# Placing the matmul operands of a four-stage transformer kernel at one offset modulo 512 bytes, and masking the attention scores first

## The chip, the cores and the metric

The kernel runs on one core of a Trainium2 chip. The metric is the device time of one execution in microseconds (us), the median of three runs. TensorE does the matmuls; VectorE (DVE), ScalarE (ACT) and GpSimd (POOL) prepare operands and take results; SyncE (SP) starts the loads.

## The reference

The input is `x`, 2 sequences of 512 tokens with 512 features, all float32. Four blocks follow, each `x = x + block(layernorm(x))`:

```python
# attention: 32 query heads, 8 key/value heads of 128, rotary q and k
scores = einsum('bhtd,bhsd->bhts', q, k) / sqrt(128)
scores = where(tril(ones((512, 512))), scores, -inf)
out = (softmax(scores) @ v) @ wo
# feed-forward, twice: (silu(x @ Wg.T) * (x @ Wu.T)) @ Wd.T, 512 -> 1376 -> 512
# mixer: in_proj (512 -> 18560), conv of 4 taps + silu, state-space scan over
# 128 heads of 64 with a state of 128, gate, group norm, out_proj (8192 -> 512)
```

## The kernel before, in words

**Products.** Every large matrix is split into a high and a low float32r half, and `product` (L89) makes one product of three matmuls: low weights by high data (L91), high by low (L92), high by high (L93). The first operand of `matmul` is the stationary one (128 by 128, loaded ahead of the matmul), the second is the moving one (up to 512 columns); a row of the trace names the moving operand first. `start=True` opens an accumulation in PSUM, and later matmuls add to it.

**Stages.** `program` (L1772) runs them one after another: load, layernorm, `attention` (a loop over the 8 key/value heads), layernorm, `feed_forward`, layernorm, `mixer_tables` and `mixer` (8 groups, each once per sequence: 16 half-groups), layernorm, `feed_forward`, store. Each stage has one instruction stream for each engine, written out by hand, and the engines meet at semaphores only.

**Attention.** A list of items in `attention` (L213) sets the order on every engine: K, V and Q project (12 matmuls of 512 columns: four products), X transposes V, S makes the scores of one query head, T and U transpose the probabilities, O multiplies them by V, W is the output projection (12 matmuls of 512 columns). An S item (L421 to L435) has one step for each block of 128 query rows, in the order `ROW_ORDER = [3, 2, 0, 1]`, so over 512, 384, 128 and 256 keys. Three PSUM banks hold the scores: row block 3 in bank 0, blocks 2 and 0 in bank 1, block 1 in bank 2. Each step is a product and, at its end, a bf16 matmul (L434) of an identity by the mask, which adds -1e30 above the diagonal of the 128 columns of the diagonal block, and signals `score_full`. Before a step into bank 0, 1 or 2, TensorE waits until 1, 3 or 4 exponentials of the head before have read it. VectorE takes row maxima, ScalarE the exponentials and then the normalisation, on which the next T item waits. An O item (L450 to L465) has the same twelve product widths as an S item, in the same order 512, 384, 128, 256, and no mask.

**Feed-forward.** For each of 11 tiles of 128 hidden features: gate and up projections (weights `w_hi`, `w_lo` by `xT_hi`, `xT_lo`; 48 matmuls of 512 columns), then the down projection (`hT` by `d`).

**Mixer.** Each half-group has 18 projections (`w` by `xT`, 12 matmuls of 512 columns each, bound for the banks A, Y, S), with four transposes after the projections numbered 0, 1, 2, 4, 5 and every even one from 6, and two tiny sums after number 3. So in a half-group 8 projections stand alone between such interruptions, and 10 stand in five pairs. Then come four chunks of the scan: exponents in bf16 (L1288 to L1293), the product within the chunk (L1311), state products (L1318, L1328), and between them an output product of 24 matmuls of 512 columns (`o` by `u`, bank O).

**Where the tensors lie.** `Scope.sb` takes tensors from SBUF one after another, each at the next free byte of the partition, rounded up to 32 bytes, and gives them back at the end of the scope. Sizes in bytes of one partition, before:

- `keep` (whole program): resid, xT_hi, xT_lo (16384 each), ident (512), ident16 (256), half (32)
- `rope` (attention): cos, sin (2048 each), mask16 (256), stage (12288); then attention's own tensors, each a multiple of 512 up to the four small row tables at the end
- feed-forward: only multiples of 512
- `tables` (mixer): three of 4096, conv (1600), norm (256), skip (512), ones (8), pick (4096), unpick (32), future16 (256)
- `mixer`: raw, w and o (multiples of 512), conv_s (200), norm_s (32), then acc to gateT (multiples of 512), cum_s (1536), six tables of 256, skip_s (64), parts (1024), and cb, pairs, x_dt, x_late, skip_x, y, state, u, u_hi, u_lo, square (multiples of 512)

Of the kernel before, what the change touches and what calls it, by code (L numbers as in the profile page):

```python
# [24 lines left out]
BF16 = mybir.dt.bfloat16  # L25

P = 128
# [3 lines left out]
ST = SEQ // P  # L31
# [15 lines left out]
MH, GROUPS = 128, 8  # L47
# [40 lines left out]

def product(pe, out, w_hi, w_lo, x_hi, x_lo, first, last):  # L89

    pe.matmul(out, w_lo, x_hi, start=first, stop=False)  # L91
    pe.matmul(out, w_hi, x_lo, start=False, stop=False)  # L92
    return pe.matmul(out, w_hi, x_hi, start=False, stop=last)  # L93

# [118 lines left out]
def attention(nc, keep, w_qkv, w_o):  # L213

    resid, xT_hi, xT_lo, ident = (keep[n] for n in ("resid", "xT_hi", "xT_lo", "ident"))
    cos, sin, ident16, mask16 = (keep[n] for n in ("cos", "sin", "ident16", "mask16"))
    NQ = BATCH * REP
    PIECES = REP + 2

    ROW_ORDER = [3, 2, 0, 1]  # L220
# [71 lines left out]
    with Scope(nc, "at") as s:  # L292
# [5 lines left out]
        q_hi, q_lo = s.sb("q_hi", [P, 4, SEQ], F32R), s.sb("q_lo", [P, 4, SEQ], F32R)  # L298
        k_hi, k_lo = s.sb("k_hi", [P, BATCH, SEQ], F32R), s.sb("k_lo", [P, BATCH, SEQ], F32R)
# [3 lines left out]
        o_hi, o_lo = s.sb("o_hi", [P, BATCH, REP, SEQ], F32R), s.sb("o_lo", [P, BATCH, REP, SEQ], F32R)  # L303
        rowmax, negmax = s.sb("rowmax", [P, 2, ST]), s.sb("negmax", [P, 2, ST])
        rowsum, rowinv = s.sb("rowsum", [P, 2, ST]), s.sb("rowinv", [P, 2, ST])

        proj = [s.ps(f"proj{i}") for i in range(2)]
        score = [s.ps(f"score{i}") for i in range(3)]
        turned = [s.ps(f"turned{i}") for i in range(2)]
        ov = s.ps("ov")  # L310

        S_AT = {3: (0, 0), 2: (1, 0), 0: (1, 384), 1: (2, 0)}


# [75 lines left out]
        def _(pe):  # L390
# [5 lines left out]
            def step(kv, turns, last):  # L396
                for x in turns:
# [22 lines left out]
                    elif kind == "S":  # L420

                        pe.wait_ge(rope_lo, ROPES + rope_of(b, idx, "Q", x.load) + 1)
                        if idx == 0 and b == 1:
                            pe.wait_ge(rope_lo, ROPES + rope_of(b, 0, "K", x.load) + 1)
                        for m, t in enumerate(ROW_ORDER):
                            bk, at = S_AT[t]

                            freed = {0: 1, 1: 3, 2: 4}[bk]
                            if t != 0:
                                pe.wait_ge(exp_done, ST * (NQ * x.load + NQ + n - 1) + freed)  # L430
                            w = (t + 1) * P
                            product(pe, score[bk][:, at:at + w], q_hi[:, idx, t * P:(t + 1) * P],
                                    q_lo[:, idx, t * P:(t + 1) * P], k_hi[:, b, 0:w], k_lo[:, b, 0:w], True, False)
                            pe.matmul(score[bk][:, at + t * P:at + w], ident16[:], mask16[:],  # L434
                                      start=False, stop=True).then_inc(score_full, 1)  # L435
                    elif kind in "TU":
# [339 lines left out]
def mixer(nc, keep, w_mix):  # L776
# [8 lines left out]
    NC = ST  # L785
# [12 lines left out]
    with Scope(nc, "mx") as s:  # L798
        raw = s.sb("raw", [P, 2, KT, P])
        w_hi, w_lo = s.sb("w_hi", [P, WS, KT, P], F32R), s.sb("w_lo", [P, WS, KT, P], F32R)  # L800
        o_hi, o_lo = s.sb("o_hi", [P, MT, HID], F32R), s.sb("o_lo", [P, MT, HID], F32R)
        conv_s, norm_s = s.sb("conv_s", [P, CONVS, 5]), s.sb("norm_s", [P, MT])
        acc, act_x = s.sb("acc", [P, 2, SEQ]), s.sb("act_x", [P, 2, SEQ])
# [3 lines left out]

        cum_s, dt_s, total_s = s.sb("cum_s", [P, NC, 6, GH]), s.sb("dt_s", [P, NC, GH]), s.sb("total_s", [P, NC, GH])
        rest_s, grow_s, chunk_s, late_s = (s.sb(n, [P, NC, GH]) for n in ("rest_s", "grow_s", "chunk_s", "late_s"))
        skip_s = s.sb("skip_s", [P, GH])  # L810
        parts = s.sb("parts", [96, SEQ], BF16)
# [8 lines left out]
        u_hi, u_lo = s.sb("u_hi", [P, MT, P], F32R), s.sb("u_lo", [P, MT, P], F32R)  # L820
        square, square_sum = s.sb("square", [P, MT // 2, P]), s.sb("square_sum", [P, 2, P])
        mean_square, rstd = s.sb("mean_square", [P, 1]), s.sb("rstd", [P, 1])

# [948 lines left out]
def program(nc, a, out):  # L1772
    with Scope(nc, "keep") as s:
# [3 lines left out]
            "ident": s.sb("ident", [P, P]), "ident16": s.sb("ident16", [P, P], BF16),  # L1777
            "half": s.sb("half", [P, TT]),
        }
        with Scope(nc, "rope") as r:  # L1780
            keep["cos"], keep["sin"] = r.sb("cos", [P, SEQ]), r.sb("sin", [P, SEQ])
            keep["mask16"] = r.sb("mask16", [P, P], BF16)
            keep["stage"], keep["raw_q"] = r.sb("stage", [P, KT, (REP + 2) * HD]), r.sem("raw_q")
            load_inputs(nc, a["x"], a["cos"], a["sin"], a["w_qkv"], keep)
            layernorm(nc, keep, "n0")
            attention(nc, keep, a["w_qkv"], a["w_o"])
# [3 lines left out]
        with Scope(nc, "tables") as m:  # L1790
            for name in ("dt", "cum", "total"):
                keep[name] = m.sb(name, [P, CHUNKS, MH])
            keep["conv"] = m.sb("conv", [P, GROUPS * (2 + GW // P), 5])
            keep["norm"] = m.sb("norm", [P, MH * 64 // P])
            keep["skip"], keep["ones"] = m.sb("skip", [P, MH]), m.sb("ones", [P, 2])
            keep["pick"] = m.sb("pick", [96, MH // GROUPS, P], BF16)
            keep["unpick"] = m.sb("unpick", [96, MH // GROUPS], BF16)
            keep["future16"] = m.sb("future16", [P, P], BF16)
            mixer_tables(nc, keep, *(a[n] for n in ("w_dt", "dt_bias", "a_log", "conv", "norm", "d_skip")))
            mixer(nc, keep, a["w_mix"])  # L1800
# [84 lines left out]
```

## Time and profile before

| | |
|---|---|
| three runs, median | 3487.85 us (3486.13 to 3488.79) |
| the profiled execution's own time | 3479.68 us |
| its span | 3478.0 us |
| mean granted TensorE clock | 0.964 |
| TensorE busy with matmuls | 3222.4 us, 93% |
| VectorE, ScalarE, GpSimd busy | 56%, 45%, 38% |
| attention's matmuls | 30 to 883 us |
| feed-forwards' matmuls | 908 to 1096 us and 3281 to 3471 us |
| mixer's matmuls | 1156 to 3256 us |

The span is what the trace covers. The profiled execution's own time is 1.7 us more than its span, and 8.2 us under the median of the three runs. Matmuls overlap, so the time that one takes of the stream is the distance from its start to the start of the next, not its duration. Some matmul records are missing from the trace, so a count can be a little short.

### The profile page before, as it was taken

The page shows a single profiled execution, that of the slowest core. Times are in us where ns is not written, and L with a number is a line of the kernel's source. Part 1 is how long each engine was busy: PE and PEld are TensorE (multiplying, and loading weights), DVE is VectorE, ACT ScalarE, POOL GpSimd, SP SyncE. Part 2 cuts the span into 40 slices and gives each one's busy share as a digit, 9 for nine tenths or more (in the row PEclk, how much of TensorE's full clock was granted, in tenths as well). Part 3 has the DMA queues.
Part 4 walks back from the last instruction along what each step waited for, and adds up shares of the span by engine and source line. Part 5 has one row for each costly group of instructions (what it writes and reads, how often), then busy time and mean ns, then how long its engine had stood idle before and what let it go on. Part 6 is the DMA issues. An engine that isn't in the chain of part 4 may idle for free. (4 is left out here: it accounts for less than half of the span.)

```text
span 3478.0 us, 52555 instructions
## 1 busy us (share of the span) xinstructions
PE 3222.4 (93%) x16700; PEld 2558.2 (74%) x16700; DVE 1962.9 (56%) x3062; ACT 1548.0 (45%) x3028; POOL 1330.4 (38%) x940
## 2 busy tenths in 40 slices
PE   6999999999797799999999999989989999999798
PEld 5878787787676567767767767767767767767586
DVE  5566666566442365575466465565565575566441
ACT  3566555555221535435534535435435435534220
POOL 3343433342122344344344344444344344344221
PEclk9999999999898899999999989999999999999899
DMA  1000000000110211211111201211211201211011
GB/s 61 31 30 30 27 21 12 30 30 1 42 50 13 67 32 43 62 31 43 62 32 42 62 28 46 58 33 44 59 33 43 62 31 43 65 30 36 31 47 45
DMA packets 66555, 138.29 MB, mean 40 GB/s; under 512 B 7008, under 2 KB 8416, under 8 KB 65312
## 3 DMA queue, kind: packets, MB, share of 16 engines
q1 hardware_dynamic: 66336, 135.53, 12.7%
q8 instruction: 118, 1.93, 0.2%
q14 instruction: 101, 0.83, 0.1%
HBM read 133.41 MB, written 2.10 MB: 39 GB/s over the span
## 5 line engine op out<-in xcount | busy, mean ns | idle before, releaser
L993 POOL TENSOR_TENSOR mx_w_lo<-mx_raw,mx_w_hi 128x512 fp32r<-128x512 f32 x288 | 371.3, 1292 | 434.2 <-ACT mx_w_hi L1064 434.2
L981 POOL TENSOR_TENSOR mx_u_lo<-mx_u,mx_u_hi 128x512 fp32r<-128x512 f32 x130 | 173.6, 1337 | 384.4 <-ACT mx_u_hi L1049 384.4
L1311 PE MATMUL mx_Y<-mx_x_dt,mx_pairs 128*128 128x64 f32 x2048 | 285.3, 285 | 8.2 <-DVE mx_pairs L1463 8.2
L1049 ACT ACTIVATE mx_u_hi<-mx_u 128x512 fp32r<-128x512 f32 x130 | 82.0, 631 | 439.9 <-DVE mx_u L1399 439.9
L1311 PEld LDWEIGHTS mx_Y<-mx_x_dt,mx_pairs 128*128 128x128 f32 x2048 | 263.8, 201 | 11.0 <-DVE mx_pairs L1463 10.4
L1006 POOL TENSOR_TENSOR mx_skip_x<-mx_x_tok,mx_skip_s 128x1024 f32<-128x1024 f32 x64 | 149.1, 2330 | 296.5 <-DVE mx_y L1482 198.3
L365 POOL TENSOR_TENSOR at_by_cos<-at_by_cos,at_by_sin 128x512 f32<-128x512 f32 x80 | 103.2, 1290 | 366.3 <-DVE at_by_sin L507 366.3
L91 PE MATMUL mx_O<-mx_o_hi,mx_u_lo 128*128 128x512 f32 x520 | 223.0, 429 | 21.3 <-DVE mx_mean_square L1411 21.3
L1429 DVE SCALAR_TENSOR_TENSOR mx_acc<-mx_A,mx_conv_s,mx_acc 128x511 f32<-128x511 f32 (+2 forms) x192 | 143.5, 747 | 148.5 <-ACT mx_acc L1083 144.0
L1064 ACT ACTIVATE mx_w_hi<-mx_raw 128x512 fp32r<-128x512 f32 x288 | 178.4, 625 | 105.5 <-DMA mx_raw<-in_w_mix 104.7
L1429 DVE SCALAR_TENSOR_TENSOR mx_acc<-mx_Y,mx_conv_s,mx_acc 128x511 f32<-128x511 f32 (+2 forms) x192 | 143.6, 748 | 130.1 <-ACT mx_acc L1083 125.6
L92 PE MATMUL mx_O<-mx_o_lo,mx_u_hi 128*128 128x512 f32 x520 | 216.1, 416 | 0.0
L93 PE MATMUL mx_O<-mx_o_hi,mx_u_hi 128*128 128x512 f32 x520 | 215.0, 414 | 0.0
L596 ACT ACTIVATE at_prob<-at_score,at_negmax 128x512 f32<-128x512 f32 (+3 forms) x256 | 131.5, 526 | 160.1 <-DVE at_negmax L526 160.1
L1120 ACT ACTIVATE mx_A<-mx_A 128x512 f32<-128x512 f32 x256 | 144.0, 575 | 120.8 <-PE mx_A L1293 117.0
L1463 DVE TENSOR_TENSOR mx_pairs<-mx_A,mx_cb 128x512 f32<-128x512 f32 x256 | 169.8, 683 | 34.7 <-ACT mx_A L1120 26.0
L91 PE MATMUL at_proj<-keep_xT_hi,at_wq_lo 128*128 128x512 f32 x384 | 160.9, 419 | 18.2 <-DVE at_by_sin L507 13.6
L91 PE MATMUL mx_A<-keep_xT_hi,mx_w_lo 128*128 128x512 f32 x384 | 158.2, 412 | 17.4 <-POOL mx_w_lo L993 17.4
L1399 DVE TENSOR_TENSOR mx_u<-mx_T,mx_gateT 128x512 f32<-128x512 f32 x130 | 89.4, 688 | 136.5 <-PE mx_T L1209 136.5
L91 PE MATMUL f_bank<-keep_xT_hi,f_w_lo 128*128 128x512 f32 (+1 forms) x352 | 141.3, 401 | 19.2 <-POOL f_w_lo L1652 19.2
L91 PE MATMUL mx_S<-keep_xT_hi,mx_w_lo 128*128 128x512 f32 x384 | 157.4, 410 | 1.4 <-POOL mx_w_lo L993 1.2
L91 PE MATMUL mx_Y<-keep_xT_hi,mx_w_lo 128*128 128x512 f32 x384 | 157.6, 410 | 0.5 <-POOL mx_w_lo L993 0.3
(228 smaller groups left out, 9154.9 us busy)
## 6 DMA issues: line engine op xcount, KB each, us to landing
mx_raw<-in_w_mix SPq DMA_DIRECT2D x352, 256.0 KB, 2.6
rope_stage<-in_w_qkv SPq DMA_DIRECT2D x8, 1536.0 KB, 6.3
f_raw<-in_L_gu SPq DMA_DIRECT2D x20, 512.0 KB, 3.2
rope_stage<-in_w_o SPq DMA_DIRECT2D x8, 1024.0 KB, 5.4
f_d_raw<-in_L_d SPq DMA_DIRECT2D x20, 256.0 KB, 3.0
keep_resid<-in_x SPq DMA_DIRECT2D x1, 2048.0 KB, 8.5
out<-keep_resid SPq DMA_DIRECT2D x1, 2048.0 KB, 7.4
f_raw<-in_L_gu_tail SPq DMA_DIRECT2D x2, 384.0 KB, 3.5
```

What stands on the lines that cost most here:

```text
L91: pe.matmul(out, w_lo, x_hi, start=first, stop=False)
L92: pe.matmul(out, w_hi, x_lo, start=False, stop=False)
L93: return pe.matmul(out, w_hi, x_hi, start=False, stop=last)
L596: act.activation(prob[:, n % 2, P_AT[t]:P_AT[t] + w], score[bk][:, at:at + w], ACT.Exp, bias=negmax[:, n % 2, t:t + 1], scale=SCALE, accum ...
L981: pool.tensor_tensor(u_lo[:, m], u[:, m], u_hi[:, m].bitcast(F32), ALU.subtract)\
L993: pool.tensor_tensor(w_lo[:, n % WS], raw[:, load_no(w.b, "w", n) % 2], w_hi[:, n % WS].bitcast(F32), ALU.subtract).then_inc(q["w_lo"], 1)
L1006: pool.tensor_tensor(heads(skip_x[:]), heads(x_tok[:, c]), skip_s[:].unsqueeze(2).to_broadcast([P, GH, HW]), ALU.mult)\
L1064: act.activation(w_hi[:, n % WS], raw[:, load_no(w.b, "w", n) % 2], ACT.Copy)\
L1120: act.activation(A[n % 2][:], A[n % 2][:], ACT.Exp).then_inc(q["e_done"], 1)
L1311: mm = pe.matmul(Y[k // 2][:, at:at + HW], pairs[:, n % PS, h], x_dt[:, col:col + HW], start=True, stop=True)
L1429: dve.scalar_tensor_tensor(acc[:, ci % 2, t:], ring[n % RING][:, 0:SEQ - t], conv_s[:, ci, 3 - t:4 - t], acc[:, ci % 2, t:], ALU.mult, ALU ...
L1463: dve.tensor_tensor(pairs[:, n % PS], A[n % 2][:].rearrange("p (h t) -> p h t", h=4), cb[:, (n // QUADS) % 2].unsqueeze(1).to_broadcast([P ...
```

## The change

Tensors move and fillers are added, so that most matmul operands start at one offset modulo 512 bytes; the space reserved at the start of SBUF gets smaller, which makes room. In attention the four small row tables move into one tensor of the scope `rope`. In an S item TensorE waits once for all four exponentials of the head before, then three bf16 mask matmuls open the three score banks (the middle one covers both diagonal blocks of bank 1 with one matmul of 256 columns), and the products add to them. The last matmul of each product signals `score_full`.

```diff
-def product(pe, out, w_hi, w_lo, x_hi, x_lo, first, last):
+def product(pe, out, w_hi, w_lo, x_hi, x_lo, first, last, **kw):
...
-        rowmax, negmax = s.sb("rowmax", [P, 2, ST]), s.sb("negmax", [P, 2, ST])
-        rowsum, rowinv = s.sb("rowsum", [P, 2, ST]), s.sb("rowinv", [P, 2, ST])
+        rowmax, negmax, rowsum, rowinv = (keep["rows"][:, n].rearrange("p (a t) -> p a t", a=2) for n in range(4))
...
+        DIAGONALS = [(384, 1), (256, 2), (128, 1)]
...
-                        for m, t in enumerate(ROW_ORDER):
+                        pe.wait_ge(exp_done, ST * (NQ * x.load + NQ + n))
+                        for bk, (at, blocks) in enumerate(DIAGONALS):
+
+                            pe.matmul(score[bk][:, at:at + blocks * P].rearrange("p (n t) -> p n t", n=blocks),
+                                      ident16[:], mask16[:].unsqueeze(1).to_broadcast([P, blocks, P]), start=True,
+                                      stop=False, skip_group_check=True)
+                        for t in ROW_ORDER:
                             bk, at = S_AT[t]
-
-                            freed = {0: 1, 1: 3, 2: 4}[bk]
-                            if t != 0:
-                                pe.wait_ge(exp_done, ST * (NQ * x.load + NQ + n - 1) + freed)
                             w = (t + 1) * P
                             product(pe, score[bk][:, at:at + w], q_hi[:, idx, t * P:(t + 1) * P],
-                                    q_lo[:, idx, t * P:(t + 1) * P], k_hi[:, b, 0:w], k_lo[:, b, 0:w], True, False)
-                            pe.matmul(score[bk][:, at + t * P:at + w], ident16[:], mask16[:],
-                                      start=False, stop=True).then_inc(score_full, 1)
+                                    q_lo[:, idx, t * P:(t + 1) * P], k_hi[:, b, 0:w], k_lo[:, b, 0:w], False, True,
+                                    skip_group_check=True).then_inc(score_full, 1)
...
-        conv_s, norm_s = s.sb("conv_s", [P, CONVS, 5]), s.sb("norm_s", [P, MT])
...
-        cum_s, dt_s, total_s = s.sb("cum_s", [P, NC, 6, GH]), s.sb("dt_s", [P, NC, GH]), s.sb("total_s", [P, NC, GH])
-        rest_s, grow_s, chunk_s, late_s = (s.sb(n, [P, NC, GH]) for n in ("rest_s", "grow_s", "chunk_s", "late_s"))
-        skip_s = s.sb("skip_s", [P, GH])
         parts = s.sb("parts", [96, SEQ], BF16)
...
         square, square_sum = s.sb("square", [P, MT // 2, P]), s.sb("square_sum", [P, 2, P])
+        cum_s, dt_s, total_s = s.sb("cum_s", [P, NC, 6, GH]), s.sb("dt_s", [P, NC, GH]), s.sb("total_s", [P, NC, GH])
+        rest_s, grow_s, chunk_s, late_s = (s.sb(n, [P, NC, GH]) for n in ("rest_s", "grow_s", "chunk_s", "late_s"))
+        skip_s = s.sb("skip_s", [P, GH])
+        conv_s, norm_s = s.sb("conv_s", [P, CONVS, 5]), s.sb("norm_s", [P, MT])
...
             "half": s.sb("half", [P, TT]),
+            "to_512": s.sb("to_512", [P, 56]),
         }
         with Scope(nc, "rope") as r:
+            keep["mask16"], keep["rows"] = r.sb("mask16", [P, P], BF16), r.sb("rows", [P, 4, 2 * ST])
+            r.sb("to_512", [P, 32])
             keep["cos"], keep["sin"] = r.sb("cos", [P, SEQ]), r.sb("sin", [P, SEQ])
-            keep["mask16"] = r.sb("mask16", [P, P], BF16)
...
             for name in ("dt", "cum", "total"):
                 keep[name] = m.sb(name, [P, CHUNKS, MH])
+            keep["pick"] = m.sb("pick", [96, MH // GROUPS, P], BF16)
...
-            keep["pick"] = m.sb("pick", [96, MH // GROUPS, P], BF16)
...
             keep["future16"] = m.sb("future16", [P, P], BF16)
+            m.sb("to_512", [P, 96])
...
-    nc = bacc.Bacc("TRN2", target_bir_lowering=False, num_devices=1)
+    nc = bacc.Bacc("TRN2", target_bir_lowering=False, num_devices=1, dynamic_dma_scratch_size=2048)
```

## Rows read from the trace of the kernel before

**Rows 1.** Page: engines' busy time; the granted clock in 40 slices
```profile
PE 3222.4 (93%) x16700; PEld 2558.2 (74%) x16700; DVE 1962.9 (56%) x3062; ACT 1548.0 (45%) x3028; POOL 1330.4 (38%) x940
...
PEclk9999999999898899999999989999999999999899
```

**Rows 2.** Waits of TensorE, 1400 to 1660 us: total us, times, longest
```profile
PE mx_A L1288 <- DVE mx_pairs L1463: 5.9, 3, 2.9
PE mx_O L91 <- DVE mx_mean_square L1411: 2.6, 1, 2.6
```

**Rows 3.** Timeline of TensorE, feed-forward: start us, us, instruction (24 matmuls between each pair)
```profile
950.14 0.40 PE L91 MATMUL f_bank<-keep_xT_hi,f_w_lo 128*128 128x512 f32 x1
...
955.74 0.40 PE L91 MATMUL f_bank<-keep_xT_hi,f_w_lo 128*128 128x512 f32 x1
...
1050.03 0.39 PE L91 MATMUL f_bank<-f_d_hi,f_hT_lo 128*128 128x512 f32 x1
...
1055.47 0.39 PE L91 MATMUL f_bank<-f_d_hi,f_hT_lo 128*128 128x512 f32 x1
```

**Rows 4.** Timeline of TensorE, output projection (W): 11 matmuls, then 33
```profile
359.98 0.39 PE L92 MATMUL at_proj<-at_wo_lo,at_o_hi 128*128 128x512 f32 x1
...
362.51 0.39 PE L91 MATMUL at_proj<-at_wo_hi,at_o_lo 128*128 128x512 f32 x1
...
369.99 0.39 PE L91 MATMUL at_proj<-at_wo_hi,at_o_lo 128*128 128x512 f32 x1
```

**Rows 5.** Timeline of TensorE, mixer: 23 matmuls from each first row on
```profile
1447.26 0.40 PE L92 MATMUL mx_A<-keep_xT_lo,mx_w_hi 128*128 128x512 f32 x1
...
1452.63 0.60 PE L1263 MATMUL mx_T<-keep_ident,mx_act_x 128*128 128x128 f32 x4
1452.98 0.48 PE L91 MATMUL mx_Y<-keep_xT_hi,mx_w_lo 128*128 128x512 f32 x1
...
1533.41 0.40 PE L92 MATMUL mx_O<-mx_o_lo,mx_u_hi 128*128 128x512 f32 x1
...
1538.78 0.49 PE L1209 MATMUL mx_T<-keep_ident,mx_y 128*128 128x128 f32 x3
```

**Rows 6.** Timeline of TensorE, attention: T, S, Q, part of T, Q, O, T
```profile
300.35 1.03 PE L447 MATMUL at_turned<-keep_ident,at_prob 128*128 128x128 f32 x8
...
301.14 0.48 PE L91 MATMUL at_score<-at_k_hi,at_q_lo 128*128 128x512 f32 x1
...
303.50 0.48 PE L91 MATMUL at_proj<-keep_xT_hi,at_wq_lo 128*128 128x512 f32 x1
...
303.82 0.39 PE L92 MATMUL at_proj<-keep_xT_lo,at_wq_hi 128*128 128x512 f32 x1
...
306.37 0.38 PE L447 MATMUL at_turned<-keep_ident,at_prob 128*128 128x128 f32 x2
...
306.82 0.40 PE L92 MATMUL at_proj<-keep_xT_lo,at_wq_hi 128*128 128x512 f32 x1
...
309.40 0.39 PE L91 MATMUL at_ov<-at_pT_hi,at_v_lo 128*128 128x512 f32 x1
...
311.31 0.93 PE L447 MATMUL at_turned<-keep_ident,at_prob 128*128 128x128 f32 x7
```

**Rows 7.** Page, part 5: the number of matmuls of one product line
```profile
L91 PE MATMUL mx_O<-mx_o_hi,mx_u_lo 128*128 128x512 f32 x520 | 223.0, 429 | 21.3 <-DVE mx_mean_square L1411 21.3
...
L91 PE MATMUL f_bank<-keep_xT_hi,f_w_lo 128*128 128x512 f32 (+1 forms) x352 | 141.3, 401 | 19.2 <-POOL f_w_lo L1652 19.2
```

**Rows 8.** Timeline of TensorE, bf16 matmuls of 128 columns and their successor
```profile
1503.03 0.38 PE L1293 MATMUL mx_A<-mx_parts,tables_pick 96*128 96x128 bf16 x4
1503.25 1.06 PE L1311 MATMUL mx_Y<-mx_x_dt,mx_pairs 128*128 128x64 f32 x8
```

**Rows 9.** Windows: us, five engines' busy us and instructions, PEclk, DMA, GB/s
```profile
2211.74:2347.47 135.73, 125.87 (x656) 97.27 (x657) 82.55 (x116) 62.35 (x111) 58.57 (x40) 0.96 0.18 52
...
1947.82:2087.46 139.64, 130.52 (x656) 101.18 (x657) 82.63 (x116) 62.43 (x111) 58.52 (x40) 0.93 0.17 50
```

More of the change, by code:

```diff
@@ L86, in block @@
         return self.stack.enter_context(self.nc.Block())
-def product(pe, out, w_hi, w_lo, x_hi, x_lo, first, last):
-    pe.matmul(out, w_lo, x_hi, start=first, stop=False)
-    pe.matmul(out, w_hi, x_lo, start=False, stop=False)
-    return pe.matmul(out, w_hi, x_hi, start=False, stop=last)
+def product(pe, out, w_hi, w_lo, x_hi, x_lo, first, last, **kw):
+    pe.matmul(out, w_lo, x_hi, start=first, stop=False, **kw)
+    pe.matmul(out, w_hi, x_lo, start=False, stop=False, **kw)
+    return pe.matmul(out, w_hi, x_hi, start=False, stop=last, **kw)
 def load_inputs(nc, x, cos, sin, w_qkv, keep):
```

## The prediction, made before the changed kernel was run

> **What bounds the kernel now.** I read the page first: TensorE has matmuls in flight for 3222 of 3478 us, the next engine is at 56%, and the granted clock is below full in some slices only [rows 1]. Then the waits of TensorE in one mixer group of 260 us: the largest two make 8.5 us of it [rows 2]. So the length of TensorE's own stream sets the time, and a change counts by what it takes out of that stream. Durations overlap there (a 512-column matmul has 0.40 us and the next starts after 0.23), so I read the timeline by starts.
>
> **Where the operands lie.** The sizes give each start modulo 512, counted from the start of `keep`. Before: xT 0, ident 0. The seven sizes of `keep` end at 288, so all feed-forward tensors lie at 288. In attention 288 + 256 (mask16) = 32, for weights, q, k, v, prob, pT, o and w_o alike. In the mixer w and o lie at 416, u and pairs at 224. After: the filler of 224 bytes brings the end of `keep` to 0; in `rope` 256 + 128 + 128 = 512; in `tables` 64 + 256 + 0 + 32 + 32 + 256 + 384 = 1024; the mixer's small tables go behind the large ones. All float32r operands are then at 0. The smaller reserve moves everything by one number and costs nothing: no POOL instruction starts a transfer here.
>
> **What equal offsets are worth.** Before already has both kinds, and the timeline tells them apart. Feed-forward, w at 288 and xT at 0: 24 matmuls in 5.60 us, 233.3 ns each. Down projection, both at 288: 24 in 5.44 us, 226.7 ns [rows 3]. Attention's output projection, both at 32: 33 in 7.48 us, 226.7 ns again, with other engines busy beside it; but right after an S item its first 11 take 2.53 us, 230.0 ns [rows 4]. So equal offsets give 226.7 in the steady state and 230.0 in the first eleven after an interruption. Unequal offsets stay near 233 everywhere: mixer projections, 0 and 416: 23 in 5.37 us; mixer output, 224 and 416: 23 in 5.37 us [rows 5]; Q projections, 0 and 32: 11 in 2.55 and 11 in 2.58 us [rows 6]. Four unequal pairs are slow, two equal ones are fast, and the two places of the fast ones (32 and 288) occur in slow pairs too; so it is the pair, not the place of one tensor, that goes with the time. It is a correlation; a cause is not shown by it.
>
> **The sum, part by part.**
> (a) Feed-forward gate and up: 352 by 3 lines = 1056 matmuls [rows 7], all in one run: 1056 x 6.6 ns = 7.0 us.
> (b) Mixer projections: 16 half-groups, 8 tiles alone and 5 pairs in each. Alone: 11 at 233.5 = 2.57 against 2.53 us, 0.04 saved. A pair: 23 in 5.37 against 2.53 + 12 x 0.2267 = 5.25 us, 0.12 saved. 16 x (0.32 + 0.60) = 14.7 us.
> (c) Mixer output: 520 x 3 = 1560 matmuls [rows 7], 65 runs of 24: 65 x 0.12 = 7.8 us.
> (d) K, Q and V: 96 tiles of 12, each after an interruption: 96 x (2.565 - 2.53) = 3.4 us.
> Together 32.9 us. Bounds: every matmul of the 7224 at 230.0, so 3.3 ns each, 24 us; every one at 226.7, 48 us.
> (e) Masks. An O item is an S item without masks: 1.91 us, from 309.40 to 311.31 [rows 6]. The S item takes 2.36 us (301.14 to 303.50), and the Q item behind it starts with 0.32 in place of 0.23. On the other side, a product's long first step is partly the short last one of the transposes before it: eight take 0.79 us, four take 0.35 [rows 5, 6], so a step is 0.11, eight would be 0.88, and 0.09 comes back. So four masks cost 0.45 + 0.09 - 0.09 = 0.45 us a head, 0.11 each. After: three masks in a row. A bf16 matmul of 128 columns takes 0.055 when another bf16 one follows (four in 0.22 us [rows 8]); the one of 256 columns 0.11; the last, with a float32r product behind it, 0.11 as now. Sum 0.28, saved 0.17, by 64 heads 11 us. Bounds: each opening costs the full 0.11 and the wide one 0.055 more, 0.39, 4 us saved; the last one free of its edge too, 0.22, 15 us saved.
> (f) The new wait for all four exponentials of the head before: nothing. On TensorE the T item of that head always stands before the next S item, and it waits for the normalised rows, which come after the exponentials. If it did bite, everything in TensorE's queue would stand behind it, and VectorE's maxima behind that. VectorE's first row maximum comes 0.2 us later, its last no later; the waits on score_full lose the mask's time.
> (g) Bf16 and small operands, 128-column transposes (ident 0 against 32, 160 or 224, which become equal): transposes start every 0.11 us whichever of these differences they have. I take 0; bounds -6 and +6 us for some 2000 of them (10 a head, some 75 a half-group, by the code) at 3 ns either way, half of what equal offsets do to a 512-column product.
> (h) Given back: at the lower clock I count no gain, and a mean clock of 0.964 says that about 7% of the time is such: 2 us. In the scan TensorE waits for VectorE's `pairs` and the mean of squares [rows 2], and a faster output product ends in a longer wait there: half of (c), 4 us.
> Sum: 32.9 + 11 - 6 = 38 us. The profiled execution gives 3479.7 - 38 = 3441.7 us; it stands 8.2 us under the median of the runs, so the median goes from 3487.9 to 3450 us. The bounds: 24 + 4 - 10 = 18 and 48 + 15 = 63 us.
>
> **Low clock, the largest unknown.** The granted clock has two levels, 2.4 and 1.2 GHz. Two like half-groups differ by how long the lower one was granted: 135.7 us at a granted clock of 0.96, 139.6 us at 0.93 [rows 9]. With a shorter stream the waits fall elsewhere in time, so some low stretches may appear and some go; with 16 half-groups at 3.9 us I allow 8 us to either side.
>
> **Rivals.**
> 1. The offset is not the cause, only the masks count. For it: the pairs differ also in what data and banks they use. Against it: four pairs against two in five stages, all in order. Time: 3487.9 - 11 = 3477 us. The Trainium skill ("TensorE: Matmul & The Clock Gate", "Step-by-step: what each phase is for") says TensorE reads stationary and moving operands through two independent ports, so that loading the next weights takes nothing from the running matmul; by that rule offsets would do nothing and this would be the time. The rows at 226.7 and 233.3 ns speak against its being the whole story. Chance 0.10.
> 2. Everything gets to the bf16 step. A bf16 matmul of 512 columns stands 0.22 us (four of 128 columns in 0.22 [rows 8]); were equal offsets at all tensors to bring some 9000 float32r matmuls of 512 columns from 226.7 to 220, 60 us more would go: 3390 us. The same page ("Wait — 56ns, not 53.3ns?") has 215.7 ns for the warm back-to-back gap at 512 columns. Against it: both fast stages have equal pairs and stop at 226.7. Chance 0.02.
> 3. Slower: the shorter stream turns the extra low-clock stretch of rows 9 from one half-group into the rule. It is worth 3.9 us in each; from 12 of 16 on it takes back the 38 us and the 7 us beyond. In all 16: 3450 + 62 = 3512 us. For it: TensorE waits some 2.8 us just ahead of the scan in each. Against: of the half-groups before, only single ones show it. Chance 0.03.
> 4. The change doesn't do what it says: offsets as in rival 1, and three openings in a row, one of them twice as wide, cost what four masks did: no change, 3487 us. Chance 0.05.
> The forecast itself: 0.80.
>
> **How the numbers follow.** About 0.2%, 7 us, is what a measurement of this kernel can tell from no change. The forecast's bounds are 3425 to 3470; with the clock's 8 us at the upper end and less at the lower, where all bounds would have to fall together, the range is 3428 to 3474. It leaves out the rivals, 0.2. Faster: the forecast, rival 2 and most of rival 1 (3477 is 11 us under): 0.90. Same: rival 4 and the tail of rival 1: 0.07. Slower: rival 3: 0.03.
>
> **What would show it.** Right: 24 gate matmuls in 5.44 us; a mixer pair in 5.25 us; an S item from first mask to the next item's start in about 2.2 us with no long first matmul after it; TensorE's waits per mixer group at 8 to 11 us; a mixer group shorter by 2.5 us. Wrong: gate matmuls still at 233 ns (rival 1); a row maximum late and T waiting more than 0.7 us for the probabilities; more slices of PEclk at 8.

## The result, and the profile after

The changed kernel takes 3425.42 us in the median (3422.58 to 3428.04, four runs), the kernel before 3487.52 us beside it on the same chip (3486.13 to 3488.79, four runs). The ratio is 0.9822, with a 95% interval from 0.9805 to 0.9839: 62 us less, where 38 were forecast. It lies 2.6 us below the lower end of the range. The profiled execution has 3422.58 us (its span is 3420.9), 57.1 us less than the profiled one before: that one stood 8.2 us under its median, this one 2.8.

The page of the changed kernel, busy time and granted clock, answers to [rows 1]:

```profile
PE 3169.5 (93%) x16636; PEld 2561.6 (75%) x16636; DVE 1957.5 (57%) x3062; ACT 1549.6 (45%) x3028; POOL 1330.7 (39%) x940
...
PEclk9999999999898899999999999999999999999899
```

TensorE has 64 matmuls fewer, one a head (three masks for four), and 53 us less in flight; the other engines do what they did. The 8 that stood alone in the middle of the mixer is gone.

Feed-forward, 24 matmuls apart in the timeline (start, duration, instruction), answers to [rows 3]:

```profile
929.66 0.39 PE L91 MATMUL f_bank<-keep_xT_hi,f_w_lo 128*128 128x512 f32 x1
...
935.10 0.39 PE L91 MATMUL f_bank<-keep_xT_hi,f_w_lo 128*128 128x512 f32 x1
```

5.44 us for 24, 226.7 ns each, where it was 5.60. The mixer's projections and output at full clock answer to [rows 5]. Between the two rows of each pair stand 21 matmuls in the first and 22 in the second:

```profile
1703.02 0.40 PE L92 MATMUL mx_Y<-keep_xT_lo,mx_w_hi 128*128 128x512 f32 x1
...
1708.05 0.39 PE L93 MATMUL mx_S<-keep_xT_hi,mx_w_hi 128*128 128x512 f32 x1
...
1765.81 0.39 PE L92 MATMUL mx_O<-mx_o_lo,mx_u_hi 128*128 128x512 f32 x1
...
1771.06 0.60 PE L1211 MATMUL mx_T<-keep_ident,mx_y 128*128 128x128 f32 x4
```

Projections: 22 steps in 5.03 us (228.6 ns), which is 5.26 for the 23 of the prediction's test (it said 5.25). Output: 23 in 5.25, before 5.37. An S item, answering to [rows 6]:

```profile
295.21 1.04 PE L449 MATMUL at_turned<-keep_ident,at_prob 128*128 128x128 f32 x8
296.09 0.38 PE L429 MATMUL at_score<-rope_mask,keep_ident 128*128 128x128 bf16 x3
296.28 0.48 PE L91 MATMUL at_score<-at_k_hi,at_q_lo 128*128 128x512 f32 x1
...
298.29 0.40 PE L91 MATMUL at_proj<-keep_xT_hi,at_wq_lo 128*128 128x512 f32 x1
298.53 0.39 PE L92 MATMUL at_proj<-keep_xT_lo,at_wq_hi 128*128 128x512 f32 x1
```

From the first mask to the Q item 2.20 us (forecast 2.2, before 2.36 and a long first step behind it), and Q's first step is now 0.24. The eight transposes ahead take 0.88, also as forecast.

The stages, in one windows view of the changed kernel, columns as in [rows 9]: attention, gate and up of the first feed-forward, mixer, gate and up of the second, each from its first matmul's start to its last one's:

```profile
30.54:866.53 835.99, 793.67 (x4351) 684.88 (x4352) 516.45 (x975) 471.57 (x1197) 304.52 (x239) 0.99 0.07 23
891.38:1012.59 121.21, 121.21 (x527) 98.81 (x528) 55.53 (x63) 34.33 (x44) 24.71 (x11) 0.99 0.14 47
1135.55:3201.57 2066.02, 1970.95 (x10532) 1548.47 (x10532) 1246.82 (x1782) 954.59 (x1673) 919.91 (x626) 0.97 0.16 46
3226.92:3349.35 122.43, 122.43 (x527) 99.72 (x528) 55.53 (x63) 33.30 (x43) 24.70 (x11) 0.98 0.14 46
```

Cut in the same way, the kernel before has 852.59, 124.43, 2099.81 and 125.69 us. So attention gave 16.6 us (forecast (d) and (e): 14.4), the feed-forwards 6.5 ((a): 7.0), the down projections 0 (59.7 us each, before and after), and the mixer 33.8, where (b), (c) and (h) make 16.5. Of the 24.6 us between forecast and result, 17 lie in the mixer, 2 in attention, and 5.4 in the distance between the profiled execution and the median, which the forecast carried over from before as 8.2.

### The profile page after: what moved, and what is told of

Read it like the earlier page. It is cut to its first block and busy times, and to the rows that moved or that the text cites. A ratio compares the mean times of both kernels' runs of the same rounds, so it can differ in the third digit from the quotient of the medians.

```text
span 3420.9 us, 52322 instructions
## 1 busy us (share of the span) xinstructions
PE 3169.5 (93%) x16636; PEld 2561.6 (75%) x16636; DVE 1957.5 (57%) x3062; ACT 1549.6 (45%) x3028; POOL 1330.7 (39%) x940
## 5 line engine op out<-in xcount | busy, mean ns | idle before, releaser
L91 PE MATMUL mx_O<-mx_o_hi,mx_u_lo 128*128 128x512 f32 x520 | 217.0, 417 | 18.8 <-DVE mx_mean_square L1413 18.7
L92 PE MATMUL mx_O<-mx_o_lo,mx_u_hi 128*128 128x512 f32 x520 | 209.0, 402 | 0.0
L598 ACT ACTIVATE at_prob<-at_score,rope_rows 128x512 f32<-128x512 f32 (+3 forms) x256 | 131.7, 527 | 149.9 <-DVE rope_rows L528 149.9
L91 PE MATMUL at_proj<-keep_xT_hi,at_wq_lo 128*128 128x512 f32 x384 | 155.7, 405 | 18.2 <-DVE at_by_sin L509 13.6
L91 PE MATMUL mx_A<-keep_xT_hi,mx_w_lo 128*128 128x512 f32 x384 | 156.6, 408 | 17.1 <-POOL mx_w_lo L995 17.0
L91 PE MATMUL f_bank<-keep_xT_hi,f_w_lo 128*128 128x512 f32 (+1 forms) x352 | 139.2, 395 | 19.8 <-POOL f_w_lo L1654 19.8
L91 PE MATMUL mx_S<-keep_xT_hi,mx_w_lo 128*128 128x512 f32 x384 | 156.1, 407 | 1.5 <-POOL mx_w_lo L995 1.5
L91 PE MATMUL mx_Y<-keep_xT_hi,mx_w_lo 128*128 128x512 f32 x384 | 155.6, 405 | 0.0
```

Of the source, the lines that this page charges most:

```text
L91: pe.matmul(out, w_lo, x_hi, start=first, stop=False, **kw)
L92: pe.matmul(out, w_hi, x_lo, start=False, stop=False, **kw)
L598: act.activation(prob[:, n % 2, P_AT[t]:P_AT[t] + w], score[bk][:, at:at + w], ACT.Exp, bias=negmax[:, n % 2, t:t + 1], scale=SCALE, accum ...
```

## The experiments

Each "before" below is the unchanged kernel, timed in the same job. Low clock means time at the lower of the two levels, added up over a stage from the granted clock of the trace. A spacing is the mean of start-to-start steps of 512-column products at full clock; the first step behind another kind of instruction is left out.

### The two halves of the change, alone

`offsets_only` is the changed kernel with the masks, and the waits for single exponentials ahead of them, as before (the cut shows the masks alone):

```diff
-                        for bk, (at, blocks) in enumerate(DIAGONALS):
...
+                        for m, t in enumerate(ROW_ORDER):
...
+                            pe.matmul(score[bk][:, at + t * P:at + w], ident16[:], mask16[:],
+                                      start=False, stop=True).then_inc(score_full, 1)
```

> The changed layout with the S item of before (four masks at the products' ends). Theory (both parts count, and add up): attention alone loses the masks' gain, so the median is 11 us above the changed kernel's 3425.4 us, near 3437 us, 50 us under before. Rival (the offsets do nothing and the masks or the granted clock made the gain): within 10 us of before, 3478 us or more. Gate products of the feed-forward stand at 226.7 ns by the theory and at 233.3 ns by the rival.

Measured: 3439.16 against 3485.01 us, ratio 0.9875 (0.9849 to 0.9901).

`masks_only` is the other half: the new S item, with every tensor where it lay before (no fillers, the mixer's small tables ahead of the large ones, the default reserve).

> The layout of before with three mask matmuls opening a head's banks. Theory: 11 us under before, near 3476 us; an S item with its masks takes 2.2 us in place of 2.36, the long first step of the item behind it is gone, and the projections stay at 233 ns. Rival (most of the gain came with the masks, or a shorter attention moves the stretches of low granted clock in the mixer by itself): 3460 us or less, with fewer low stretches in the mixer than the 137 us of before.

Measured: 3465.58 against 3485.01 us, ratio 0.9942 (0.992 to 0.9964). Its gate matmuls are still slow, and its masks are already cheap. Two stretches of its timeline:

```profile
297.04 0.38 PE L430 MATMUL at_score<-rope_mask,keep_ident 128*128 128x128 bf16 x3
297.24 0.48 PE L91 MATMUL at_score<-at_k_hi,at_q_lo 128*128 128x512 f32 x1
...
925.03 0.40 PE L91 MATMUL f_bank<-keep_xT_hi,f_w_lo 128*128 128x512 f32 x1
...
930.63 0.40 PE L91 MATMUL f_bank<-keep_xT_hi,f_w_lo 128*128 128x512 f32 x1
```

The halves give 45.9 and 19.4 us (50 and 11 were expected), 65 together, beside the 62 of the whole. In attention, with half of the low-clock time taken out of each stage (851.77 with 30.0, 843.26 with 28.7, before 852.59 with 23.9, both 835.99 with 20.5), they give 3.8, 11.7 and together 14.9 us: terms (d) 3.4 and (e) 11, and they add up. The mixer has no masks, yet in the profiled execution of `masks_only` it takes 2106.07 us, 6 longer than before, with 172 against 137.5 us of low clock (that execution stands 10 us over the median of its kernel). It is the first sign that the clock moves by itself.

### What about the offsets counts

`all_shifted_by_32` keeps all of them equal, at another place:

```diff
     with Scope(nc, "keep") as s:
+        s.sb("shift", [P, 8])
```

> The changed kernel with 32 bytes put ahead of everything: every operand keeps its distance to every other, and all stand 32 bytes further on. Theory (only the pair's distance counts): the same time as the changed kernel, 3425 us, gate products at 226.7 ns. Rival (it is the place itself, a multiple of 128 bytes, that is fast): back to about 233 ns at every float32r product of 512 columns, 3460 us or more.

Measured: 3426.75 us, ratio 0.9841 (0.9817 to 0.9864), every spacing as in the changed kernel. The place does not count.

`four_distances` puts a stage's own tensors at a distance from xT of 480 bytes (attention), 128 (mixer), 64 and 256 (the two feed-forwards):

```diff
     with Scope(nc, "at") as s:
+        s.sb("shift", [P, 120])
...
     with Scope(nc, "mx") as s:
+        s.sb("shift", [P, 32])
...
     with Scope(nc, tag) as s:
+        s.sb("shift", [P, 16 if tag == "f0" else 64])
```

> The changed kernel with another distance between stationary and moving operands in each stage: K, Q and V projections 480 bytes, first feed-forward's gate and up 64, the second's 256, the mixer's projections 128; the mixer's output product and both down projections keep equal offsets. Theory (any distance but zero modulo 512 is slow): 233 ns in all four, 227 ns at the equal ones; the kernel is slower than the changed one by what the projections gained, some 25 to 30 us. Rival (a shorter period, such as 64, 128 or 256 bytes, is what must agree): the stages whose distance is a multiple of that period stay at 226.7 ns.

Measured: 3453.56 us, ratio 0.9911 (0.9883 to 0.9939). Distances 480, 128 and 64 are all slow (232.6, 232.8 and 233.1 ns). Distance 256 is not. Its timeline, first feed-forward (64) and then the second (256), 24 matmuls apart:

```profile
914.99 0.39 PE L91 MATMUL f_bank<-keep_xT_hi,f_w_lo 128*128 128x512 f32 x1
...
920.59 0.39 PE L91 MATMUL f_bank<-keep_xT_hi,f_w_lo 128*128 128x512 f32 x1
...
3300.21 0.39 PE L91 MATMUL f_bank<-keep_xT_hi,f_w_lo 128*128 128x512 f32 x1
...
3305.65 0.39 PE L91 MATMUL f_bank<-keep_xT_hi,f_w_lo 128*128 128x512 f32 x1
```

5.60 us and 5.44 us. So I tried 256 everywhere, with `s.sb("shift", [P, 64])` in all three places.

> The changed kernel with 256 bytes put ahead of attention's, both feed-forwards' and the mixer's own tensors, so that all weights stand 256 bytes (modulo 512) from xT and everything else in a stage stays equal. In the run with four distances the one at 256 was fast (227.1 ns) and those at 64, 128 and 480 slow. Theory (offsets have to agree modulo 256 only): the same as the changed kernel, 3425 us, projections at 227.1 ns in the feed-forwards and 229 ns elsewhere. Rival (256 was fast by something particular to the second feed-forward): slow again in the first one, in attention and in the mixer, 3450 us or more.

Measured: 3430.68 against 3496.25 us, ratio 0.9832 (0.9795 to 0.9868), with 227.1 ns in gate and up and 229.0 in the mixer's projections, as in the changed kernel. **What counts is the distance modulo 256 bytes, not 512.** The prediction took 512 from the change. Nothing in the kernel before could tell them apart: its unequal pairs are 32, 192, 288 and 416 bytes apart, none a multiple of 256. All distances tried are multiples of 32.

`single_operands_off_by_64` moves one tensor of a pair at a time: w_lo alone in the first feed-forward, the down weights in the second, u in the mixer.

```diff
         w_hi = s.sb("w_hi", [P, 2, KT, 2 * P], F32R)
+        if tag == "f0":
+            s.sb("shift", [P, 16])
         w_lo = s.sb("w_lo", [P, 2, KT, 2 * P], F32R)
...
+        if tag == "f1":
+            s.sb("shift", [P, 16])
         d_raw = s.sb("d_raw", [P, DR, HID])
...
+        s.sb("shift", [P, 16])
         u_hi, u_lo = s.sb("u_hi", [P, MT, P], F32R), s.sb("u_lo", [P, MT, P], F32R)
```

> The changed kernel with 64 bytes ahead of w_lo in the first feed-forward (w_hi stays at xT's offset), ahead of d in the second (down product unequal, gate and up equal), and ahead of u in the mixer (output product unequal, projections equal). Theory (what matters is the stationary operand against the moving one): down projection of the second feed-forward at 233 ns in place of 226.9, mixer output at 233.3 in place of 228.5, mixer projections at 229; in the first feed-forward only matmuls beside a load of w_lo are slow, so a mean of 229 to 231 ns. Rival (the moving operand's place alone, or the weights' place alone, counts): one of the down and output products stays fast.

Measured: 3450.29 us (one run). u against o 64 bytes apart: 233.3 ns, from 228.5, while the projections of the same stage stay at 229. In gate and up, the step from line 91, the only one that reads w_lo, has 235.5, where the mean of all three was 227.1, and lines 92 and 93, whose own pairs are equal, have 228.5 and 229.4; the mean is 231.1. The down projection, with all three pairs off, comes to 228.9 only, where 233 was expected (by line 231.5, 226.4 and 228.9). So a matmul can be slow for its own operands, but the cost is not a fixed 6.4 ns for each off pair, and neighbours with equal operands get slower by about 2 ns. The weights of the next matmul are loaded while one runs (in the kernel before, those of an L92 start at 306.59 us, beside the matmul of L91 that started at 306.51), and these runs do not tell which of the two loads meets the moving operand. What sets the size stays open.

### Where the mixer's extra 17 us come from

I split the time between starts in the mixer, before and after, by kind of instruction, with TensorE's waits apart. Projections fell by 14.0 us (forecast (b) 14.7). Output products fell by 16.8 us: about 7 by their spacing ((c) 7.8), the rest (9.8) because 87 of the 1560 ran at low clock where it was 138, and one costs some 190 ns more there (428 against 233 to 238). All else rose by 3.3: it had 81.1 us at low clock in place of 72.1, and half of those 9 us lost is more than the 3.3. So the clock, taken over all of TensorE's work, gave some 6 us here (135.1 and 122.5 us of low clock outside the waits, half of the difference) and not 9.8. The waits fell by 6.3. The waits of TensorE in one later group, 2171 to 2427 us, answer to [rows 2]:

```profile
PE mx_A L1290 <- DVE mx_pairs L1465: 5.9, 3, 2.8
PE mx_O L91 <- DVE mx_mean_square L1413: 2.6, 1, 2.6
```

Nothing was given back there. What changed is where the low clock falls. One group's two long waits and what follows each, in the changed kernel:

```profile
1717.54 0.61 PE L1290 MATMUL mx_A<-tables_future,keep_ident 128*128 128x512 bf16 x1 [2.80 <-DVE mx_pairs L1465]
...
1718.37 0.63 PE L1295 MATMUL mx_A<-mx_parts,tables_pick 96*128 96x128 bf16 x4
...
1728.64 0.38 PE L1295 MATMUL mx_A<-mx_parts,tables_pick 96*128 96x128 bf16 x4
...
1747.20 0.47 PE L91 MATMUL mx_O<-mx_o_hi,mx_u_lo 128*128 128x512 f32 x1 [2.62 <-DVE mx_mean_square L1413]
...
1748.58 0.63 PE L92 MATMUL mx_O<-mx_o_lo,mx_u_hi 128*128 128x512 f32 x1
1749.00 0.63 PE L93 MATMUL mx_O<-mx_o_hi,mx_u_hi 128*128 128x512 f32 x1
...
1751.39 0.39 PE L93 MATMUL mx_O<-mx_o_hi,mx_u_hi 128*128 128x512 f32 x1
1751.62 0.40 PE L91 MATMUL mx_O<-mx_o_hi,mx_u_lo 128*128 128x512 f32 x1
```

Brackets are the wait ahead of an instruction. Pick matmuls of the same kind have 0.63 us each behind the wait and 0.38 ten us later; the output products stand 0.42 apart and then 0.23. The two low stretches of this group (10.24 and 3.41 us) start at 1717.04 us, within the first wait, and at 1747.76, 0.56 us behind the second.

Two theories. One, the layout itself: with both pairs equal, fewer output products ran at low clock in all of after, `offsets_only`, `all_shifted_by_32` and `distance_256_everywhere` (87 to 116) than in before, `masks_only` and `four_distances` (138 to 166). Two, the timing: a changed length of the group moves the waits against the clock. A first test delays the mixer by 2 us, by three needless copies of ScalarE while its buffers are zeroed (they leave the output as it is), in both kernels:

```diff
+                for k in range(3):
+                    act.wait_ge(zeroed, 5 + k)
+                    act.activation(o_lo[:, 0], y[:, 0:1].to_broadcast([P, HID]), ACT.Copy).then_inc(zeroed, 1)
```

> The changed kernel with three more copies of 512 elements on ScalarE before the mixer's first group, so that the mixer starts about 2 us later. This asks whether the lower share of output products at the low granted clock (87 against 138 before) belongs to the shorter schedule or to where the clock's stretches happened to fall. Schedule: 85 to 115 of the 1560 are again at the low clock, and the time is 2 us above the changed kernel. Chance: the number leaves that range, by some 50 products and 10 us.

> The kernel before with the same three copies before the mixer's first group. Schedule: 135 to 170 output products at the low clock, as in the three kernels so far whose projections are slow (138, 155, 166), and 2 us above before. Chance: a number near 100 and a time 5 us or more under that.

Measured: 3431.32 and 3493.95 us (one execution each, before 3496.25), 112 and 142 output products at low clock. Neither number left the range of its layout, so nothing speaks for the starting moment; the changed one is 5.9 us over the changed kernel's median, where 2 were expected. The second test lengthens each half-group of the changed kernel, whose layout stays, by needless transposes ahead of a sum of squares:

```diff
                 w.need("sq_sum", 2 * j + 2)
+                if j == 0:
+                    for _ in range(8):
+                        pe.transpose(O[:, 0:P], ident[:], ident[:])
```

> The changed kernel with 8 needless transposes of the identity on TensorE in each half-group of the mixer, before the sums of squares of chunk 0 (17 places, about 0.87 us each, 15 us in all; their output is overwritten). With both layouts equal 87 to 116 of the 1560 output products ran at the low clock in five profiles, with one or both unequal 138 to 166 in five others. Length theory (the low stretches depend on how long a half-group is): moving half-way back to the old length brings the number up, to 115 or more. Layout theory (they depend on the speed of the output products and projections themselves): the number stays at 85 to 116 and the time is 15 us over the changed kernel, 3440 us.

> The same with 16 transposes, 1.75 us in each half-group, so that a group of two is as long as it was before the change (259.5 us against 256.0). Length theory: 138 to 166 output products at the low clock as before, and the mixer as long as before's 2100 to 2106 us. Layout theory: 85 to 116, and a mixer of 2066 to 2072 plus 30 us, 2099 us.

> The same with 24 transposes, 2.6 us in each half-group. Length theory: a number unlike that of 16 transposes, up or down, since the length has gone past the old one. Layout theory: 85 to 116, and a mixer of 2114 us.

Measured: 3447.59, 3470.97 and 3464.02 us (one execution each, before 3497.75). The mixer of the changed kernel and of these three, with 136 transposes or 15 us of work added at each step:

| | mixer us | low clock us | output products at low clock |
|---|---|---|---|
| changed | 2066.0 | 127.5 | 87 |
| longer_by_8 | 2091.6 | 157.5 | 134 |
| longer_by_16 | 2113.3 | 158.2 | 135 |
| longer_by_24 | 2107.0 | 120.2 | 102 |

The windows view of the mixer of `longer_by_16`, columns as above:

```profile
1136.38:3249.67 2113.29, 2011.52 (x10803) 1592.41 (x10804) 1246.27 (x1782) 953.35 (x1673) 918.51 (x626) 0.96 0.16 45
```

The same view of `longer_by_24`:

```profile
1136.30:3243.28 2106.98, 2011.29 (x10939) 1593.12 (x10940) 1246.11 (x1782) 954.23 (x1673) 920.04 (x626) 0.97 0.16 45
```

From the first to the second 136 matmuls more, and 6.3 us less time. The steps are 25.6, 21.7 and -6.3 us for 15 us of work each. With half of the low-clock time taken out they are 10.5, 21.4 and 12.7, so most of the unevenness is the clock's. But these are single executions, and executions of the unchanged kernel in one job lie up to 24 us apart (3473.69 to 3498.11, at granted clocks of 0.964 to 0.959). So the three do not show what the length of the stream does to the clock. What they do show is that the layout alone does not fix the number: one layout gives 87 and 135. From the fourth group on the changed kernel's groups last 256.03, 256.06, 256.14 and 255.95 us with 13.7 us of low clock in each; of the seven measured before, five lie between 258.0 and 259.8, with 10.2 to 17.1, and two have 261.6 and 263.9, with 17.1 and 23.9. From that group on the changed kernel's long low stretches start 256.00 us apart (1973.04, 2229.04, 2485.04, 2741.04 and 2997.04 us). Why its clock is lower for less time than before stays open.

### Filling the waits

If the low clock goes back to the waits, matmuls in place of the waits should remove much of it, and the difference between the kernels should come back toward the sum of the parts. `waits_filled` is the changed kernel with 12 needless bf16 matmuls into a free bank in the wait for `pairs` and 11 in that for the mean of squares, each once a group (8 times 23); `before_waits_filled` has the same in the kernel before.

```diff
+                def fill(bank, count):
+                    for _ in range(count):
+                        pe.matmul(bank[:].rearrange("p (h t) -> p h t", h=4), ident16[:],
+                                  future16[:].unsqueeze(1).to_broadcast([P, 4, P]), start=True, stop=True)
...
+                    if w.b == 0 and c == 0:
+                        w.need("out_done", 1)
+                        fill(O, 12)
...
+                    if w.b == 0 and c == 1:
+                        w.need("cb_done", 3)
+                        fill(T, 11)
                     if c:
                         out(w, c)
```

> The changed kernel with needless bf16 matmuls of 512 columns in two waits of TensorE for VectorE in each even half-group's scan: 12 before the third exponents (a wait of 2.8 us) and 11 before the output product of chunk 1 (2.6 us); they write banks that nobody needs at that time, and their output is overwritten. Low-clock theory (the stretches at 1.2 GHz in the scan follow those idle waits, and cost time that neither offsets nor masks explain): few or no low stretches are left in the mixer, which gets 20 to 40 us shorter than the changed kernel's 2066 us. Rival (the low stretches lie where they do for another reason, or cost nothing because VectorE is late anyway): the mixer stays within 5 us of 2066 us.

> The same two fillings in the kernel before. If the surplus of the change over the sum of its parts is the low clock, then with the low stretches gone from both kernels the change is worth the sum of its spacing and mask terms, 38 to 47 us between this kernel and the filled changed one, and not the 57 to 62 us seen without filling. Rival (the surplus is something else in the change): the difference stays near 60 us.

Measured: `waits_filled` 3396.61 against 3488.16 us, ratio 0.974 (0.9717 to 0.9763); `before_waits_filled` 3449.02 us, ratio 0.9878 (0.985 to 0.9906). The same place in the timeline of `waits_filled`:

```profile
1708.78 2.75 PE L1335 MATMUL mx_O<-tables_future,keep_ident 128*128 128x512 bf16 x12
1711.75 0.39 PE L1290 MATMUL mx_A<-tables_future,keep_ident 128*128 128x512 bf16 x1 [0.21 <-DVE mx_pairs L1476]
...
1712.20 0.39 PE L1295 MATMUL mx_A<-mx_parts,tables_pick 96*128 96x128 bf16 x4
```

The wait of 2.80 us is down to 0.21, and the matmuls behind it run at full clock. In the mixer, low clock fell from 127.5 to 72.4 us and the time from 2066.0 to 2037.9:

```profile
1137.08:3174.95 2037.87, 1982.47 (x10715) 1549.19 (x10716) 1249.54 (x1782) 954.50 (x1673) 915.06 (x626) 0.98 0.16 46
```

183 matmuls more, and 28 us less. The mixer of `before_waits_filled`:

```profile
1163.85:3229.06 2065.21, 2004.48 (x10715) 1549.98 (x10716) 1245.95 (x1782) 953.52 (x1673) 918.54 (x626) 0.98 0.16 46
```

Between the filled kernels the mixers differ by 27.3 us (2065.2 and 2037.9) at an equal 73 us of low clock, in place of 33.8. Spacings make 20 to 21 of it, and shorter waits 5 (60.7 and 55.4 us). The whole kernels differ by 52.4 us, which is outside the 38 to 47 that were expected; the profile of `before_waits_filled` has 42 us of low clock in attention, where the filling does nothing, against 22.9.

All executions together, and not the profiled ones alone, separate the clock from the rest. The span times the mean granted clock is, as an estimate, what an execution would take at full clock; the remainder is the clock's. (Low clock inside a wait, 1 to 6 us in the mixers here, is counted as lost too.) Means, in us:

| | executions | at full clock | the clock's |
|---|---|---|---|
| before, in three jobs | 21 | 3349.2 | 138.0 |
| `offsets_only` | 4 | 3316.6 | 122.1 |
| `masks_only` | 4 | 3332.1 | 133.4 |
| changed | 4 | 3303.8 | 119.8 |
| `before_waits_filled` | 4 | 3352.6 | 93.9 |
| `waits_filled` | 4 | 3304.6 | 90.8 |

The change is worth 45 us at full clock, and 18 more by the clock. The offsets alone have 33 of the first, where (a) to (d) make 32.9, and the masks alone 17; that the halves make 50 and the whole 45 says how far such means can be trusted. Between the filled kernels the change is worth 48 and 3. So the surplus over the sum of the parts is mostly the clock's, and it goes when the waits are filled. The filling itself brings nothing at full clock, where both kernels stay within 4 us of what they were; its 29 and 39 us are the clock's.

## Why the prediction had the rates right and its sum too small

**Equal offsets (a, b, c, d).** The rates were right: 226.7 ns in long runs, about 230 behind an interruption. Gate and up gave 6.5 us for 7.0, projections 14.0 for 14.7, output products about 7 for 7.8, K, Q and V 3.8 for 3.4. The step that was called a correlation is now shown as a cause: with the same work on the same data the distance alone was changed, and the rate followed in both directions. The modulus was wrong: 256 bytes, not 512. This cost the forecast nothing, since the change makes the distances 0 under either; it is luck.

**Masks (e), the new wait (f).** 11.7 us for 11, shown alone by `masks_only`. The wait for all four exponentials is in that figure, so whatever it costs, the masks' own saving is as much larger.

**Small operands (g).** 0 was right: transposes start every 0.11 us (109 ns) before and after.

**Given back (h).** This step failed. 4 of its 6 us were to return in longer waits of the scan. In the mixer those for `pairs` stayed, and those for the mean of squares lost one of nine. Before, then changed:

```profile
PE mx_A L1288 <- DVE mx_pairs L1463: 47.3, 24, 2.9
PE mx_O L91 <- DVE mx_mean_square L1411: 21.3, 9, 2.6
...
PE mx_A L1290 <- DVE mx_pairs L1465: 47.1, 24, 2.8
PE mx_O L91 <- DVE mx_mean_square L1413: 18.7, 8, 2.6
```

All waits of the mixer together fell by 6.3 us, not rose by 4. The fall itself is hardly the change's: `masks_only`, with the mixer as before, has 95.8 us of them, and `changed_with_pause` 101.2, beside 101.6 before and 95.1 changed.

**Low clock.** This is the step that put the result outside the range. The forecast let it take 2 us from the gain, and the change got 18 us from it (119.8 against 138.0 us, the means above), while the stream at full clock shrank by 45 where 40 were forecast (43.9 less the 4 of the waits). It took the effect for something that comes and goes in single half-groups and allowed 8 us to either side, but the range used 4 of them upward and none downward: its lower end, 3428, is above the 3425 that the bounds of the rates give by themselves. The 8.2 us between the profiled execution and the median belong to the same step. The profiled execution before had a clock of 0.964, and the 21 later ones 0.958 to 0.964, so much of that distance was the clock's and no property to carry over; after the change it was 2.8 us. These 5.4 us alone are more than the 2.6 by which the range was missed.

In the profiled pair, the mixer's 33.8 us are 14.0 and 7 by the spacings, some 6 by the clock, 6.3 by the waits, and less than 1 left over. Why the clock was lower for less time after the change no run shows; that low clock follows the waits, and most of the surplus with it, the filling shows.

**Rivals.** Rival 1, masks only, falls with `offsets_only` at 0.9875. By the Trainium skill's two ports ("TensorE: Matmul & The Clock Gate", "Step-by-step: what each phase is for") loading the next weights takes nothing from the running matmul; here the spacing changes by 6.4 ns with the distance between the two operands alone, so for these float32r matmuls the placing of one operand does take time from the stream, by whatever way. Rival 2: the equal pairs stopped at 226.7 ns again, and did not reach the bf16 step. Rival 3, a slower clock, had the right term and the wrong sign: the clock's part fell by 18 us. Rival 4 falls with `masks_only`.

## What to carry to other kernels

Keep the stationary and the moving operand of float32r matmuls a multiple of 256 bytes apart within a partition; it costs a few fillers and gives 2 to 3% of each 512-column matmul. When TensorE bounds a kernel and its clock drops behind short waits, read the low-clock time of each stage beside the waits and try filling the waits with needless bf16 matmuls: 29 us here, 3396.6 against 3425.4 in the two jobs, by matmuls that compute nothing. And where the granted clock differs between executions of one kernel, compare means of several with the clock taken out, and give the range room on both sides for a shift in every group, not for single ones.

## What was unexpected of the hardware

A matmul's spacing depends on the byte distance of its two operands modulo 256: 226.7 ns at 0 and 256, about 233 at 32, 64, 128, 192, 288, 416 and 480. Moving all operands by 32 bytes changed nothing. Bf16 matmuls of 512 columns in the exponents (218.5 ns to the next start) and transposes of 128 (109 ns) were as fast before as after.

More work can take less time: 183 needless bf16 matmuls in two kinds of waits, of 2.8 and 2.6 us, took 28 us off the mixer, and its time at the low clock fell from 127.5 to 72.4 us. Each of the two waits comes once in 256 us of otherwise dense work, and yet low clock came with each (10.24 and 3.41 us).

Executions of one kernel in one job differ in their mean granted clock (0.959 to 0.964 before) and, with it, by up to 24 us of 3488.
